# GpSimd makes the low half of the down weights in five half blocks of an expert layer

**Profiler page.** The page is one execution under the profiler, slowest core; times in us unless marked ns, Lnnn a source line. Parts: engine busy times, 40 slices in busy tenths (PEclk is TensorE's granted clock), DMA queues, the critical chain, the costliest instruction groups (busy, mean ns, idle before and its releaser), DMA issues.

```text
span 1065.7 us, 19618 instructions
## 1 busy us (share of the span) xinstructions
PE 1014.2 (95%) x7006; PEld 934.0 (88%) x7006; DVE 754.8 (71%) x2119; ACT 663.3 (62%) x1415; POOL 395.2 (37%) x480
## 2 busy tenths in 40 slices
PE   7799999999999999999999899998999999999995
PEld 6689888888878898888888799997999999999884
DVE  6778766787776787667777654347645778788894
ACT  5877767777767776677777542333334566666683
POOL 2544454545364445444554400000370122322232
PEclk8999999999999999999999999999999999999998
DMA  9500000000000000000002106664573232232231
GB/s 285 141 2 16 2 15 16 11 6 16 15 2 16 15 17 1 16 16 1 17 11 80 36 31 225 228 228 155 195 251 82 42 60 41 42 59 41 35 46 20
DMA packets 51376, 67.44 MB, mean 63 GB/s; under 512 B 9168, under 2 KB 47056, under 8 KB 50128
## 3 DMA queue, kind: packets, MB, share of 16 engines
q1 hardware_dynamic: 44128, 56.74, 16.6%
q0 software_dynamic: 7152, 9.46, 5.6%
HBM read 42.79 MB, written 23.40 MB: 62 GB/s over the span
## 4 chain that ended last, share of the span: by engine, by line
PE 69%; issue 10%; DVE 10%; ACT 5%; POOL 5%; DVEq 0%; DMA 0%; POOLq 0%; ACTq 0%
PE scores L1440 6%; PE scores L1441 5%; PE scores L1442 5%; PE shared L1440 5%; PE shared L1442 5%; PE shared L1441 5%; PE flip L1523 5%; PE summed L1440 4%; PE summed L1441 4%; PE summed L1442 4%; PE mixed L1440 3%; PE mixed L1441 3%; PE mixed L1442 3%; PE flip L1440 3%; PE flip L1442 3%
## 5 line engine op out<-in xcount | busy, mean ns | idle before, releaser
L531 POOL TENSOR_TENSOR probs<-probs,rinv 128x256 f32<-128x256 f32 (+3 forms) x252 | 177.1, 734 | 175.9 <-DVE rinv L992 175.9
L968 DVE CUSTOM_DVE_ANT_0 probs<-scores,mask 128x256 f32<-128x256 f32 (+3 forms) x252 | 118.9, 489 | 74.6 <-issue 74.6
L659 ACT ACTIVATE probs<-probs,nbias,rq 128x256 f32<-128x256 f32 (+3 forms) x252 | 164.0, 652 | 0.0
L595 POOL DMA_INDIRECT out<-y,meta x39 | 66.4, 1704 | 191.8 <-DVE y L1279 187.0
L514 POOL TENSOR_TENSOR rq<-ssq,power 128x4 f32<-128x4 f32 x80 | 82.2, 1028 | 97.5 <-DVE ssq L977 97.5
L883 DVE TENSOR_TENSOR pT_lo<-flip,pT_hi 128x512 fp32r<-128x512 f32 x160 | 103.8, 681 | 20.3 <-ACT pT_hi L665 20.1
L883 DVE TENSOR_TENSOR ew_lo<-resident,ew_hi 128x1024 fp32r<-128x1024 f32 (+3 forms) x114 | 112.8, 991 | 1.0 <-ACT ew_hi L675 0.8
L665 ACT ACTIVATE pT_hi<-flip 128x512 fp32r<-128x512 f32 x160 | 88.8, 595 | 20.9 <-PE flip L1523 20.5
L675 ACT ACTIVATE ew_hi<-resident 128x1024 fp32r (+6 forms) x114 | 97.8, 873 | 4.9 <-PE shared L1442 2.5
L675 ACT ACTIVATE h_hi<-h 128x512 fp32r<-128x512 f32 (+1 forms) x96 | 53.7, 559 | 69.5 <-DVE h L1021 69.5
L1440 PE MATMUL scores<-kT_hi,qT_lo 128*128 128x128 f32 (+3 forms) x256 | 88.6, 346 | 8.1 <-DVE rowmax L968 5.1
(11 more groups left out here) (243 smaller groups left out, 3364.3 us busy)
## 6 DMA issues: line engine op xcount, KB each, us to landing
resident<-experts SPq DMA_DIRECT2D x9, 1920.0 KB, 8.5
slots_dram<-rows_out SPq DMA_DIRECT2D x2, 2120.0 KB, 18.7
xb<-x2n_dram SPq DMA_DIRECT2D x16, 256.0 KB, 7.1
out<-y SPq DMA_DIRECT2D x16, 256.0 KB, 2.2
xb<-slots_dram SPq DMA_DIRECT2D x16, 256.0 KB, 3.2
x_tok<-x SPq DMA_DIRECT2D x16, 128.0 KB, 2.5
probs<-Wq SPq DMA_DIRECT2D x8, 256.0 KB, 6.1
wo_raw<-Wo SPq DMA_DIRECT2D x4, 512.0 KB, 8.8
```

The source lines that it names most:

```text
L531: pool.tensor_tensor(row, row, scale, ALU.mult).then_inc(s_probs, 1)
L595: pool.indirect_dma_start(out=out, out_offset=bass.IndirectOffsetOnAxis(ap=meta[:, r, EXPERTS:META].bitcast(mybir.dt.int32), axis=0), in_= ...
L659: nc.scalar.activation(row, row, ACT.Exp, bias=nbias[:, u, h:h + 1], scale=rq[:, s % KV, h:h + 1], accum_out=rowsum[:, u, h:h + 1]).then_i ...
L968: nc.vector.tensor_tensor_reduce(out=probs_of(s, h), in0=scores[p % 2][:, 0:n_keys], in1=mask[:, SEQ - n_keys:SEQ], scale=1.0, scalar=-3.0 ...
```

**Old kernel.**

| what | before |
|---|---|
| time, median of 3 runs (lowest, highest) | 1066.79 us (1065.37, 1068.11) |
| time of the profiled execution | 1067.48 us |
| its span in the trace | 1065.7 us |
| TensorE (PE) busy | 1014.2 us, 95% |
| VectorE (DVE) busy | 754.8 us, 71% |
| ScalarE (ACT) busy | 663.3 us, 62% |
| GpSimd (POOL) busy | 395.2 us, 37% |

**Reference program.**

```python
x = x + _L0_attn_ref(_layernorm(x), Wq, Wk, Wv, Wo, gq, gk)
# second half, xt = layernorm(x) as (2048, 256); 8 experts, inner width 640
scores = sigmoid(einsum('th,eh->te', xt, w_router))
topk_w, topk_i = top_k(scores, 2)
topk_w = topk_w / sum(topk_w)
gate = silu(einsum('th,eih->tei', xt, wg))
up = einsum('th,eih->tei', xt, wu)
expert_out = einsum('tei,ehi->teh', gate * up, wd)
out = einsum('te,teh->th', comb, expert_out)   # comb: the two weights of each token
out = out + shared experts (sg, su, sd)
```

**Change tried.** In the half blocks 1 to 5 of 0 to 6, GpSimd does the subtraction that makes the low half of the down weights (128 x 1280), on a semaphore of its own (`s_w_down`), on which `half_down` waits. The vector engine no longer does it there. GpSimd does it for block i right before `add_rows` of block i, which is after `add_rows` of block i-1. Block 0 and block 6 stay as they were. `HALF_HIGH` counts the high pieces, `HALF_W` the low pieces that are still the vector engine's.

```diff
--- before.py
+++ after.py
@@ -282,6 +282,7 @@
         e_raw, s_raw_second = [sem(f"e_raw{p}") for p in range(PIECES_E)], sem("e_raw_second")
         s_resident = sem("e_resident")
         e_w_hi, s_w = sem("e_w_hi"), sem("e_w")
+        s_w_down = sem("e_w_down")
         s_xb, s_turned, s_xT_hi, s_xT = sem("e_xb"), sem("e_turned"), sem("e_xT_hi"), sem("e_xT")
         s_gu = sem("e_gu")
         s_silu, s_mul, s_h_hi, s_h = sem("e_silu"), sem("e_mul"), sem("e_h_hi"), sem("e_h")
@@ -337,12 +338,14 @@
             return t[:, first:first + count_, at:at + P]
 
         HALF_HT = [(gu[1], 0, 4), (gu[3], 4, 1)]
-        HALF_W = {}
+        HALF_HIGH, HALF_W = {}, {}
         for n in range(HALF0, END):
             own = [(n, LAST)] if n == HALF0 else [(n - 1, "down")] if n - 1 > HALF0 else []
             then = [(n + 1, p) for p in range(LAST - 1)] if n + 1 < END else [(n, "down")]
             for piece in own + then:
-                HALF_W[piece] = highs_before(HALF0) + len(HALF_W) + 1
+                HALF_HIGH[piece] = highs_before(HALF0) + len(HALF_HIGH) + 1
+                if piece[1] != "down" or piece[0] == END - 1:
+                    HALF_W[piece] = highs_before(HALF0) + len(HALF_W) + 1
 
         def half_cols(piece):
             return slice(DOWN_AT, WCOLS) if piece == "down" else slice(PIECE_AT[piece], PIECE_AT[piece + 1])
@@ -597,10 +600,21 @@
                             ap=meta[:, r, EXPERTS:META].bitcast(mybir.dt.int32), axis=0),
                         in_=y[:, r % (2 * BT), :], in_offset=None, compute_op=ALU.add).then_inc(s_added, 16)
 
+            def half_down_low(n):
+
+                expert = pool.value_load(owner[0:1, bass.ds(n - ROUTED, 1)], min_val=0, max_val=EXPERTS - 1)
+                cols = half_cols("down")
+                pool.wait_ge(e_w_hi, HALF_HIGH[n, "down"])
+                pool.tensor_tensor(ew_lo[:, cols], resident[:, bass.ds(expert, 1), cols].rearrange("p a c -> p (a c)"),
+                                   f32(ew_hi[:, cols]), ALU.subtract).then_inc(s_w_down, 1)
+
             pool.wait_ge(s_meta, 16)
             for block_ in range(FULL):
                 add_rows((BT * block_, BT * block_ + 1))
+            pool.wait_ge(s_owner, 1)
             for i in range(HALVES):
+                if 0 < i < HALVES - 1:
+                    half_down_low(HALF0 + i)
                 add_rows((FULL * BT + i,))
 
         @block.scalar
@@ -1363,7 +1377,7 @@
                     half_hT(h_hi, n, first, count_), s_hT)
 
             def half_piece_low(n, expert, piece):
-                dve.wait_ge(e_w_hi, HALF_W[n, piece])
+                dve.wait_ge(e_w_hi, HALF_HIGH[n, piece])
                 cols, to = half_cols(piece), half_place(n, piece)
                 low(ew_lo[:, to], resident[:, bass.ds(expert, 1), cols].rearrange("p a c -> p (a c)"),
                     ew_hi[:, to], s_w)
@@ -1378,8 +1392,6 @@
                     half_times_up(n, 0)
                     half_piece_low(n, mine, LAST)
                 else:
-                    if n - 1 > HALF0:
-                        half_piece_low(n - 1, before_, "down")
                     half_times_up(n, 0)
                     for part in range(2):
                         half_h_low(n - 1, part)
@@ -1733,7 +1745,10 @@
                     last.then_inc(e_flip, 1)
 
             def half_down(n):
-                pe.wait_ge(s_w, HALF_W[n, LAST if n == HALF0 else "down"])
+                if HALF0 < n < END - 1:
+                    pe.wait_ge(s_w_down, n - HALF0)
+                else:
+                    pe.wait_ge(s_w, HALF_W[n, LAST if n == HALF0 else "down"])
                 pe.wait_ge(s_y, ROUTED * BT + RING2 + FULL * BT + n - HALF0 - 1)
                 pe.wait_ge(s_hT, (n - HALF0) * 2 + 2)
                 for kt in range(IT):
```

**Effect.** The kernel now needs 1.3% more time.

| what | before | after |
|---|---|---|
| time, median | 1067.45 us (4 runs) | 1081.34 us (4 runs, 1079.96 to 1082.77) |
| ratio, 95% interval | 1 | 1.0128 (1.0114 to 1.0143) |
| profiled execution, its span | 1067.48 us, 1065.7 us | 1079.96 us, 1078.2 us |
| granted clock, mean of the span | 0.988 | 0.982 |

A forecast was written before the change was run, and what follows sets the result against it. The vector engine was taken as tightest by a little, TensorE close behind; the change adds a GpSimd queue. 2.8 us plus 4 x 1.5 = 6.1 us gives +8.9 us, less perhaps 0.8 us: 1075.3 us expected, range 1071 to 1080.5 us.

The forecast's parts named there:

- The loop that it foresaw: Half blocks: down product 2.15, y and scatter start 1.23, scatter 2.07, load 0.3, subtraction 2.34, start 0.1: 8.2 us, not 6.66.
- No gain from the vector engine's relief: Five half blocks: one 1.48 us subtraction removed from each, but TensorE's idle 0.4 us per block allows at most about 2 us.
- The first product 2.8 us late: First down product that waits for GpSimd's low half: its start moves from 1028.33 to 1031.1, by 2.8 us.
- GpSimd's part of the loop, from the scatter's start to the low half, as 4.71 us: On GpSimd in each half-block turn: scatter 2.07 us, register load 0.3 us, then low-half subtraction 2.34 us.
- the 2.07 us taken from before: Scatter of block n-1's rows: holds GpSimd for 2.07 us, to 1028.48, read from the profile before.
- The 0.3 us put in for the register load: On GpSimd between scatter and low-half subtraction: an estimated 0.3 us for loading a register.
- 2.34 us: GpSimd's low-half subtraction of 1280 columns, scaled at 1.67 ns a column from its multiplies on 128 and 512 columns.
- y right behind the down product, 2.15 us after its start: In the half-block loop: down product takes 2.15 us (1021.67 to 1023.82), then 1.23 us from y to the scatter's start.
- The last block as a gain of 0.8 us: Last block: takes back perhaps 0.8 us, as its gate and up work was done during the wait.
- The lost clock as the far side of the range: TensorE, idle 2 us in each block, might lose its full clock, pushing the time to 1080 us and beyond.
- 6.1: Four intervals between the five down products, each 1.5 us longer through the loop: 6.1 us.
- 0.4 us more for dense operands: GpSimd's subtraction: dense operands may cost somewhat more than the scaling from its multiplies did; no size stated.

**Why the prediction had the right direction and too small a size.**

The main cause of the loss is a loop through GpSimd. In the changed kernel the low half of a block's down weights is made behind the scatter of the block before it. The scatter waits for y, y for the down product, and the next down product for the low half. That loop took 9.0 to 9.6 us a block where 6.66 us were enough. With the low half put ahead of the scatter the kernel took 1068.3 us, 1.0007 (0.9995 to 1.0018) of the kernel before, where the changed one stands at 1.0128. The length of the subtraction is the other half of the cause: with 128 columns in place of 1280 behind the same scatter (the low half of the others is left out) the ratio was 1.0006 (0.9995 to 1.0017).

How much each part costs is read from the traces, one execution of each kernel, from the start of block 0's down product to that of block 6:

| kernel | us | more than before |
|---|---|---|
| before | 38.10 | |
| changed | 52.16 | 14.06 |
| changed, TensorE kept busy while it waits | 50.33 | 12.23 |
| changed, y two weight pieces earlier in the vector engine's order | 46.68 | 8.58 |
| changed, low half ahead of the scatter | 38.37 | 0.27 |
| changed, 128 of the 1280 columns | 39.14 | 1.04 |

The first step down, 1.8 us, is TensorE's clock, which stayed at 1.00 in the third and fourth kernel. The second, 3.7 us, is y held up in the vector engine. The 8.6 us that are left are the loop through the scatter and GpSimd's subtraction alone.

The prediction was 1075.3 us with a range up to 1080.5 us; the changed kernel took 1081.3 us. The loop that it foresaw was there, and costs about the 8 us that it forecast; what it left out are y's wait in the vector engine and most of the end. Point by point:

- **No gain from the vector engine's relief: right in outcome.** The prediction held that TensorE, idle 0.4 us a block, allows a gain of 2 us at most. With the low half ahead of the scatter the vector engine is rid of the 1.48 us too, and the block still takes 6.66 us, since TensorE then waits 0.35 us for GpSimd. What sets that pace is another loop: the down product frees the buffer, ScalarE's copy takes 1.28 us and GpSimd's subtraction 2.96 us.
- **The first product 2.8 us late: right.** It was 2.67 us late (interval of 9.12 us in place of 6.45).
- **GpSimd's part of the loop, from the scatter's start to the low half, as 4.71 us: near in sum, wrong in its three terms.** It measured 4.50 us (1037.18 to 1041.68). The scatter held GpSimd for 1.56 us, not the 2.07 us taken from before: there it had run beside the vector engine's subtraction of 1280 columns, the very one that the change takes away. The 0.3 us put in for the register load did not show, as scatter and subtraction fill the 4.50 us. The subtraction took 2.94 us by itself, not 2.34 us; the estimate scaled an operation whose second operand was one repeated column. Behind a scatter its record reads 3.46 us, because it begins 1.04 us after the scatter's, half a microsecond before that one's end. The GPSIMD Engine Reference of the Trainium skill, section 3.1, gives about 2.6 cycles an element for two inputs, which at its 1.2 GHz makes an estimate of 2.8 us for 1280 columns; the trace's 2.94 us is close to it.
- **y right behind the down product, 2.15 us after its start: this step failed.** At full clock too y started 3.22 us after the product's start. The prediction's loop has no term for the vector engine, of whose work the change takes away 1.48 us a block. But that engine was shut out during GpSimd's subtraction. Its own subtraction with both inputs in SBUF took 3.99 us instead of 1.21 us and ended 1.08 us after GpSimd's. Behind it came another 1.21 us, 0.68 us and two short products, and only then y. So y came 3.27 us after the end of GpSimd's subtraction, in three turns of four, whatever TensorE did (from 1041.68 to 1044.95 in one of them). The sum of the turn is 3.22 + 1.24 + 4.50 + 0.05 = 9.01 us, 0.8 us more than the forecast 8.2 us: 1.07 us more for y, 0.25 us less for the rest. With y made two weight pieces earlier in the vector engine's order, it started 2.22 us after the product's start, the loop took 8.30 us, and the kernel 1075.3 us (1.0070, 1.0056 to 1.0084). That 1075.3 us is the forecast figure is partly chance: in this kernel the first interval grew by 1.7 us and not by 2.8 us, and the last grew by 0.3 us where a gain of 0.8 us had been forecast.
- **The shut-out itself** was shown apart from the loop: the kernel before with a subtraction of 1280 columns added on GpSimd, for which nobody waits, took 1078.0 us (1.0103, 1.0085 to 1.0121), and the vector engine's subtraction beside it took 3.98 us. There the vector engine still made the down halves itself, so this price can't be added to the changed kernel's. The page SBUF — State Buffer of the Trainium skill, section Who interferes with whom, states that a vector instruction with two SBUF inputs contends with a GpSimd instruction that reads SBUF, and that the loser is held for the other's whole length. The traces agree: the end came 1.07 to 1.10 us after GpSimd's, close to the 1.21 us of the operation alone, while operations with one input in PSUM kept their 0.41 and 0.69 us beside it.
- **The last block as a gain of 0.8 us: wrong in sign.** The interval before it grew by 1.4 us, as the down product of block 5 ran at half the granted clock after 2.90 us of idle time. With TensorE kept busy by transposes of no use the clock stayed at 1.00 and this interval fell from 6.42 to 5.14 us. That is still more than the 5.00 us of before, so there was no gain to be had in either case.
- **The lost clock as the far side of the range: it came, but was small.** Three of the down products, those of blocks 1, 3 and 5, ran in part or wholly at half clock. The kernel with TensorE kept busy took 1078.7 us (1.0110, 1.0085 to 1.0136); in its trace the clock is worth 1.8 us of the loss, 0.56 in the first turn of the loop and 1.28 at the end. In the other turns y waited for the vector engine anyhow. With the clock kept up the time lies inside the range, and with y made earlier it does too: it took both to leave it.

In sum: forecast 2.8 + 6.1 - 0.8 = 8.1 us, and by the 1075.3 us some 0.4 us more for dense operands; measured in the traces 2.67 + 9.97 + 1.42 = 14.1 us, less 1.6 us by which this execution was ahead at its start and end. Of the 6 us between the two, 3.9 lie in the loop and 2.2 in the last interval.

**What to carry to other kernels.**

Work given to an idle engine joins that engine's order: list what stands ahead of it there and what that waits for, and look whether a loop closes through it; here the same work put one place earlier cost nothing that could be told. An engine that was relieved is not thereby out of the loop: check whether the new work shuts it out, above all where both read two operands from SBUF, and what stands behind the operation that is shut out. Take the price of an operation from one with the same operands, not from one with a repeated column.

**What the runs showed of the hardware.**

- GpSimd's subtraction of two full operands of 128 x 1280 in SBUF took 2.94 us, the vector engine's 1.48 us.
- A subtraction of the vector engine over 1024 columns, with both inputs in SBUF, that began during GpSimd's of 1280 ended 1.07 to 1.10 us after it, whenever it had begun: it took from 1.63 to 4.22 us in place of 1.21. The other way round, two subtractions of GpSimd over 128 columns behind a scatter ended 0.29 and 0.30 us after the one of the vector engine that they met, with records of 1.88 and 1.83 us in place of 1.02.
- The scatter's hold on GpSimd was 1.56 us where no subtraction of the vector engine with both inputs in SBUF was under way as it began. Where one was, the scatter's record ended 1.42 to 1.46 us after that subtraction did, and so was longer the more of it was left: 1.80 us with y made earlier, 2.07 us in the kernel before, 2.36 us in the kernel with the low half first. The page SBUF — State Buffer of the Trainium skill, section Who interferes with whom, infers that such an instruction leaves descriptor generation alone. Here the scatter was longer beside it; whether the descriptors or the reading of the offsets waited was not tried, so that what the scatter waited for is open.
- After a wait of 2.43 to 2.90 us TensorE's granted clock was at 0.50 when the next product began or fell to it within that product; after 0.48 us, and after 1.13 us in each turn with y made earlier, it stayed at 1.00. It was not the wait alone: in the kernel with TensorE kept busy the last product followed 2.54 us of idle time and ran at 1.00.
